# Turning the first attention's queries and keys by a product with the identity in the rounded 32-bit format

### What does this kernel compute?

```python
q = (x @ Wq.T).reshape(B, T, NH, hd).transpose(0, 2, 1, 3)
k = (x @ Wk.T).reshape(B, T, NH, hd).transpose(0, 2, 1, 3)
...
att = jnp.einsum('bhtd,bhsd->bhts', q, k) / jnp.sqrt(jnp.asarray(hd, x.dtype))
...
w = jax.nn.softmax(att, axis=-1)
```

### Which lines change?

`ident` becomes a tile of the rounded format, and `turn_pair` calls a plain product of `qkt` (as the weights) with it, with `qkt` read in the rounded format, in place of a transposition of the same bits read as 32-bit. All other transpositions stay and read `ident` as 32-bit.

```diff
-        ident = sb("ident", [P, P])
+        ident = sb("ident", [P, P], F32R)
...
-            pool.memset(ident[:], 0.0).then_inc(const_zero, 1)
+            pool.memset(ident[:].bitcast(F32), 0.0).then_inc(const_zero, 1)
...
-            pool.affine_select(out=ident[:], in_=ident[:], compare_op=ALU.not_equal, fill=1.0, base=0,
+            pool.affine_select(out=ident[:], in_=ident[:].bitcast(F32), compare_op=ALU.not_equal, fill=1.0, base=0,
                                pattern=[[-1, P]], channel_multiplier=1).then_inc(consts, 1)
...
             def turn_pair(bank, h):
                 for j in range(TJ):
-                    mm = pe.transpose(ps[:, bank, P * j:P * (j + 1)],
-                                      qkt[:, j, h:h + 2].rearrange("p h c -> p (h c)").bitcast(F32), ident[:])
+                    mm = pe.matmul(ps[:, bank, P * j:P * (j + 1)], qkt[:, j, h:h + 2].rearrange("p h c -> p (h c)"),
+                                   ident[:], start=True, stop=True)
                 mm.then_inc(l_psum, 1)
...
-                                              xn[:, j, P * kh:P * (kh + 1)], ident[:])
+                                              xn[:, j, P * kh:P * (kh + 1)], ident[:].bitcast(F32))
```

More of the change, by code:

```diff
@@ L1209, in _ @@
                     for j in range(TJ):
-                        mm = pe.transpose(ps[:, bank_of(e), P * j:P * (j + 1)], ot[:, P * j:P * (j + 1)], ident[:])
+                        mm = pe.transpose(ps[:, bank_of(e), P * j:P * (j + 1)], ot[:, P * j:P * (j + 1)], ident[:].bitcast(F32))
                     mm.then_inc(l_psum, 1)
@@ L1217, in _ @@
                         for j in range(TJ):
-                            mm = pe.transpose(ps[:, bank_of(e) + kh, P * j:P * (j + 1)], xn[:, j, P * kh:P * (kh + 1)], ident[:])
+                            mm = pe.transpose(ps[:, bank_of(e) + kh, P * j:P * (j + 1)], xn[:, j, P * kh:P * (kh + 1)], ident[:].bitcast(F32))
                         mm.then_inc(l_psum, 1)
@@ L1291, in _ @@
                             mm = pe.transpose(by_tokens(bank_of(e) + i // 2)[:, i % 2, P * (j % 2):P * (j % 2 + 1)],
-                                              p1[:, j, P * i:P * (i + 1)], ident[:])
+                                              p1[:, j, P * i:P * (i + 1)], ident[:].bitcast(F32))
                     mm.then_inc(l_psum, 1)
@@ L1327, in _ @@
                     for j in range(TJ):
-                        mm = pe.transpose(ps[:, bank_of(e), P * j:P * (j + 1)], elog[:, P * j:P * (j + 1)], ident[:])
+                        mm = pe.transpose(ps[:, bank_of(e), P * j:P * (j + 1)], elog[:, P * j:P * (j + 1)], ident[:].bitcast(F32))
                     mm.then_inc(l_psum, 1)
@@ L1333, in _ @@
                     for j in range(TJ):
-                        mm = pe.transpose(ps[0:NE, bank_of(e), P * j:P * (j + 1)], sigmoid[:, j], ident[:])
+                        mm = pe.transpose(ps[0:NE, bank_of(e), P * j:P * (j + 1)], sigmoid[:, j], ident[:].bitcast(F32))
                     mm.then_inc(l_psum, 1)
```

### What does the profiler show before the change?

The page is one execution under the profiler, slowest core; times in us unless marked ns, Lnnn a source line. Parts: engine busy times, 40 slices in busy tenths (PEclk is TensorE's granted clock), DMA queues, the critical chain, the costliest instruction groups (busy, mean ns, idle before and its releaser), DMA issues.

```text
span 977.1 us, 15921 instructions
## 1 busy us (share of the span) xinstructions
PE 897.9 (92%) x5956; PEld 717.3 (73%) x5956; DVE 533.4 (55%) x1009; ACT 451.8 (46%) x780; POOL 442.0 (45%) x500
## 2 busy tenths in 40 slices
PE   5587778799999999999999999999999999989996
PEld 4454557577767788787666888887776888978885
DVE  4873554477553755666643646766553646653332
ACT  5356223256656444444545444354555443434442
POOL 3323150236758593523436373423345453345654
PEclk9689798899999999999999999999999999999999
DMA  7000010055555442446434521336434422368884
GB/s 245 1 2 1 22 33 1 33 146 193 182 163 175 144 144 70 165 113 193 126 120 139 153 76 65 119 81 195 129 127 118 135 73 79 117 174 260 247 240 120
DMA packets 55276, 120.14 MB, mean 123 GB/s; under 512 B 5600, under 2 KB 14560, under 8 KB 55200
## 3 DMA queue, kind: packets, MB, share of 16 engines
q1 hardware_dynamic: 55200, 119.13, 39.9%
HBM read 96.63 MB, written 22.41 MB: 122 GB/s over the span
## 4 chain that ended last, share of the span: by engine, by line
PE 73%; DVE 12%; POOL 6%; ACT 4%; DMA 3%; issue 2%; POOLq 0%; DVEq 0%; SPq 0%; ACTq 0%
PE ps L1356 21%; PE ps L1096 12%; PE ps L1370 11%; PE ps L1240 5%; PE ps L1104 5%; PE ps L1202 4%; PE ps L1188 3%; PE ps L1169 3%; PE ps L1303 3%; DVE negm L788 2%; PE ps L1250 2%; DVE xn L696 2%; POOL rx L666 2%; POOL ys L659 1%; DMA w<-w_split 1%
## 5 line engine op out<-in xcount | busy, mean ns | idle before, releaser
L1356 PE MATMUL ps<-xe,w 128*128 128x512 f32 x1152 | 298.8, 401 | 2.3 <-POOL w L627 1.3
L1356 PEld LDWEIGHTS ps<-xe,w 128*128 128x128 f32 x1152 | 206.5, 188 | 50.9 <-issue 4.7
L659 POOL TENSOR_TENSOR ys<-rx,ys 128x512 fp32r<-128x512 f32 x96 | 124.1, 1293 | 146.7 <-ACT ys L1073 146.3
L1370 PE MATMUL ps<-w,ys 128*128 128x256 f32 x1152 | 158.1, 287 | 7.3 <-DMA w<-w_split 3.7
L1370 PEld LDWEIGHTS ps<-w,ys 128*128 128x128 f32 x1152 | 146.2, 190 | 17.8 <-DMA w<-w_split 6.9
L788 DVE TENSOR_REDUCE negm<-ps 128x2 f32<-128x256 f32 (+3 forms) x128 | 102.8, 820 | 78.2 <-PE ps L1177 77.8
L666 POOL TENSOR_TENSOR rx<-gx,routing 128x512 f32<-128x512 f32 x88 | 114.3, 1299 | 25.8 <-POOL ys L659 13.7
L617 POOL TENSOR_SCALAR_AFFINE_SELECT pt<-pt 128x256 f32<-128x256 f32 x128 | 54.8, 432 | 152.8 <-ACT pt L999 151.8
L999 ACT ACTIVATE pt<-ps 128x1024 f32<-128x1024 f32 (+3 forms) x128 | 87.4, 707 | 76.0 <-PE ps L1188 76.0
L908 DVE SCALAR_TENSOR_TENSOR rx<-tx,rx 128x512 f32<-128x512 f32 x88 | 64.9, 737 | 97.1 <-POOL rx L666 84.1
L1066 ACT ACTIVATE hx<-ps 128x512 f32<-128x512 f32 x88 | 52.3, 595 | 76.7 <-PE ps L1356 76.5
(11 more groups left out here) (155 smaller groups left out, 1278.3 us busy)
## 6 DMA issues: line engine op xcount, KB each, us to landing
w<-w_split SPq DMA_DIRECT2D x72, 512.0 KB, 4.7
routing<-routing_kept SPq DMA_DIRECT2D x88, 256.0 KB
w<-w_split SPq DMA_DIRECT2D x72, 256.0 KB, 3.5
w_split<-w SPq DMA_DIRECT2D x24, 512.0 KB, 4.3
raw<-w_in SPq DMA_DIRECT2D x24, 256.0 KB, 3.1
w_split<-w SPq DMA_DIRECT2D x24, 256.0 KB, 3.7
raw<-w_in SPq DMA_DIRECT2D x24, 128.0 KB, 3.6
xin<-x_in SPq DMA_DIRECT2D x4, 512.0 KB, 3.8
```

What stands on the lines that cost most here:

```text
L659: pool.tensor_tensor(ys[:, n % 2, 1], rx[:], ys[:, n % 2, 0].bitcast(F32), ALU.subtract)\
L1356: mm = pe.matmul(ps[:, (U_BANK, G_BANK)[k]], w13[:, n % R13, 4 * l + 2 * k + kh], xe[:, b % 2, q, kh], start=i == 0, stop=i == len(terms) - 1)
L1370: mm = pe.matmul(by_tokens(SUM_BANK + j // 2)[:, j % 2], ys[:, n % 2, l, P * j:P * (j + 1)], w2[:, n % R2, q], start=c == 0 and i == 0 and ...
```

### How fast was the old version?

| | |
|---|---|
| median of 3 runs | 982.03 us |
| profiled execution, own time | 978.87 us |
| its span | 977.1 us |
| TensorE busy | 897.9 us (92%) |
| weight loads busy | 717.3 us (73%) |
| VectorE, ScalarE, GpSimd busy | 55%, 46%, 45% |
| mean granted TensorE clock | 0.973 |
| chain of waits, by engine | PE 73%, DVE 12%, POOL 6%, ACT 4%, DMA 3%, issue 2% |
| chain of waits, L1104 (the turns) | 5% |

### Did it help?

Slower: a run takes 0.84% more time than it did.

The changed kernel takes 991.18 us (median of 4 runs, 988.95 to 994.82) against 982.50 us; the ratio is 1.0084, with a 95% interval of 1.0053 to 1.0115. It is slower by 8.7 us, and every engine executes the same list of instructions in the same order as before.

What follows compares the result with a forecast made beforehand. TensorE was taken to bound the kernel where the change acts; 384 turns at about 23 ns less gave 8.8 us, of which some three quarters, 6.5 us, stay. Forecast 975.5 us, range 966 to 983 us.

Steps and rivals of the forecast that it cites:

- The forecast gain of 6.5 us: Over all 384 turns of head pairs: 8.8 us shorter in sum, some three quarters staying after other engines take back some.
- TensorE bounds the kernel where the change acts, and nearly all turns lie on the path: 384 turns of head pairs: 5% of the chain of waits, about 49 us of 977, or 127 ns each.
- The transposition streams two passes of 128 columns, the product one: In each turn: transposition shows 290 ns, like a 256-column rounded product's 285; halving a product's columns saves about 50 ns.
- A turn as a product takes about 100 ns in place of about 120, 384 x 23 ns are 8.8 us, of which three quarters stay: Each head-pair turn: 60 to 70 ns if only the stream counted, 100 to 118 if the load paces; 100 taken.
- The strongest way to be slower is the load, 39 ns more on every turn: Weight load paces all 384 turns: 15 us more, three quarters giving 993 us; chance of slower by over 0.2% 0.12.

### Why was the prediction wrong?

The forecast was 975.5 us, from 982; measured were 991.2 us. The main cause is TensorE's granted clock in the first attention of the first sequence. There the engine has no expert products between the turns. With 32-bit transpositions the clock was at 2.4 GHz from 48 to 51 us, and from about 58 us up to the attention's end; with the products it stayed at 1.2 GHz until about 68 us and fell again near 74 and 91 us. All of TensorE's work there ran slower, also what the change doesn't touch (32 probability products took 4.24 us in place of 2.36), and the attention's output came 9.3 us later. The forecast gain of 6.5 us, meanwhile, didn't come at all. With the product in the first sequence alone the kernel took 990.2 us, with the product in the three others 982.2 us, beside 981.9 us for the kernel before.

What held the clock down until then is how much TensorE streams, not what it computes. With products that stream the identity twice in three of four turns the clock rose by 58 us as before, and the kernel took 985.6 us; with transpositions in the rounded format, which show 221 ns at the least as the products do, in place of 270, it stayed low until about 65 us. Nor does the length of the weight load decide it: it was 189 ns with the identity streamed twice and 141 ns in the kernel before, where the clock rose by 58 us, and 141 ns with the rounded transpositions, where it didn't. The late rise accounts for 3.3 of the 9.3 us. The other 6 us arose in the later falls, and there no run shows that the streaming is the cause. The Trainium skill, "TensorE: Matmul & The Clock Gate", in "HAM oscillation — how this bites in real kernels", tells of falls of the clock behind idle gaps of TensorE. This trace has such a fall: before the change the products pause from 29 to 36 us, and the clock fell at 31 us. But it also shows the clock held down with TensorE busy for 8.6 of 10 us in the profile (48 to 58 us, clock 0.50), against 7.9 of 10 us and a clock of 0.67 before, so the busy time of the profile alone would have pointed the wrong way. Part of that busy time is the low clock itself, at which the same work lasts longer.

The profile before showed where the clock was low, in tenths for 40 slices of the span:

```profile
PEclk9689798899999999999999999999999999999999
```

Point by point:

- "TensorE bounds the kernel where the change acts, and nearly all turns lie on the path": right, by the chain of waits. But this was taken for one steady state. The prediction priced the turns at the full clock only and put at nothing what a shorter stream does to the clock, although the profile before showed the clock at 0.6 to 0.9 in slices of the first fifth. This is the step that failed first of all: the term left out measured 9.3 us.
- "The transposition streams two passes of 128 columns, the product one": right. The shortest product shows 220 ns, the shortest transposition 270 ns, the 50 ns foreseen. This right step is what kept the clock down until about 68 us.
- "A turn as a product takes about 100 ns in place of about 120, 384 x 23 ns are 8.8 us, of which three quarters stay": wrong, the second step that failed. (The 23 ns stand in no row; 127 ns of the chain of waits less 100 would give 27 ns, 10.4 us.) Groups of twelve take 1.29 to 1.59 us with the product and 1.31 to 1.57 us with the transposition, and with the product in three of four sequences the kernel took 0.2 us more, within the noise. The shorter stream is worth something only where the load stays short: a transposition of the same rounded bits, which streams as the product does but loads in 141 ns, as the 32-bit one does, takes 0.98 to 1.34 us for twelve. That is about 26 ns less a turn than in the kernel before, where 23 were forecast. The product's load of 188 to 192 ns takes that gain back. With it, double the columns in three of four turns made twelve only 1.63 us long in place of 1.59. That the load sets the product's pace is argued from these, since no run changed the load and nothing else. The Trainium skill, "TensorE: Matmul & The Clock Gate", section "Back-to-back issue gap", says that the spacing of products is set by both the load and the product. This trace agrees: with the long load the turns come 108 to 132 ns apart at 128 columns and 111 to 136 ns with 256 in three of four, with the short load and the short stream 82 to 112 ns.
- "The strongest way to be slower is the load, 39 ns more on every turn": the time came out on this side, and at roughly this size (8.7 us for 11), but by luck, not for this cause. It would have cost 11 us spread over all turns; where three quarters of them were products, the kernel lost nothing.

Still open: why the clock, once up, falls at 74 and 91 us with the product and not with the 32-bit transposition. The amount streamed doesn't settle it: with the identity streamed twice the clock fell too, at 75 and 88 us, and with rounded transpositions at 76 and 89 us, for some 3 us each time where the changed kernel had 10 and 7 us; with the product in the first sequence alone the same turns saw it fall at 74, 87 and 101 us. No run looked at those moments by themselves.

### What carries over to other kernels?

A change that makes TensorE's work lighter, without making its part of the chain shorter, can cost clock where the engine has no other work between: price each stretch by the granted clock in its own windows, before and after, and ask what happens to the engine's streaming there. Before paying with a longer weight load for a shorter stream, see which of the two spaces the instructions; where it is the load, a shorter stream brings nothing. To turn tiles already in the rounded format, reading them in that format as a transposition kept the short load and had the short stream: 975.7 us beside 981.9 us (ratio 0.9925), in spite of the low clock in the first sequence.

### What was not expected of the hardware?

- The granted clock was 0.50 from 48 to 58 us with TensorE shown busy for 8.56 of 10 us, and 1.00 from 78 to 88 us before the change with it busy for 7.74 of 10 us: the profile's busy share doesn't tell which level is granted.
- A weight load of the same 128 x 128 tile shows 188 to 192 ns for a rounded product and 141 ns for a transposition, whether 32-bit or rounded.
- At 1.2 GHz twelve products of 128 columns take as long as twelve of which nine stream 256 (2.82 us both), and as long as twelve 32-bit transpositions; twelve rounded transpositions take 1.76 us.
